# Attention scores of a two-graph tile: the s_i and mask term summed on POOL, one DVE add inside PSUM, and leaky ReLU split between ScalarE and DVE

### What does this kernel compute?

```python
mask = adjacency_matrix.astype(jnp.float32) + jnp.eye(n, dtype=jnp.float32) > 0
for l in range(attn_w.shape[0]):
    si = x @ attn_w[l, :d]
    sj = x @ attn_w[l, d:]
    scores = si[:, :, None] + sj[:, None, :] + attn_b[l]
    scores = jnp.where(scores >= 0, scores, 0.2 * scores)
    scores = jnp.where(mask, scores, -jnp.inf)
    attn = jax.nn.softmax(scores, axis=-1)
    agg = jnp.einsum('bij,bjd->bid', attn, x)
    h = layernorm(x + agg, g1[l], beta1[l])
    ff = jax.nn.gelu(h @ W1[l] + b1[l], approximate=False) @ W2[l] + b2[l]
    x = layernorm(h + ff, g2[l], beta2[l])
```

### What does the change do?

POOL adds s_i and the mask of unit `s` into a new tile `si_off`, after `diag`. DVE adds `si_off` to `ps_s` in place, in one instruction for all four tiles, where it had one instruction for each tile. At the end of ACT's chunk 3 a new ACT instruction takes relu(0.8 t) from `ps_s` into `positive`. DVE then makes `leaky` as 0.2 t + positive; this, the row maximum and the subtraction of it stand at the beginning of DVE's chunk 4 and no longer in its chunk 3. TensorE writes the transposed `h` over `ps_s` after `leaked` and not after `scored`.

```diff
@@ gpsimd @@
                     nc.gpsimd.tensor_tensor(diag[:, :, :], delta[:, :].unsqueeze(1).to_broadcast([P, R, N]),
                                             s_ij[:, s.j % 2, 1, :].unsqueeze(2).to_broadcast([P, R, N]), ALU.mult).then_inc(diag_ready, 1)
+                    pool.wait_ge(off_ready, s.group() + 1)
+                    wait(pool, scored, s.done(1))
+                    nc.gpsimd.tensor_tensor(si_off[:, :, :], off[s.j % TEAM][:, :, :],
+                                            s_ij[:, s.j % 2, 0, :].unsqueeze(2).to_broadcast([P, R, N]), ALU.add).then_inc(si_off_ready, 1)
@@ scalar @@
                         for r in HALVES[1]:
                             nc.scalar.activation(h[:, r, :], u[:, r, :], ACT.Identity, bias=shift[:, LN_U, r:r + 1],
                                                  scale=rstd[:, LN_U, r:r + 1]).then_inc(h_ready, 1)
+                    if c == 3 and s.there():
+
+                        act.wait_ge(scored, s.done(1, 1))
+                        wait(act, leaked, s.done(1))
+                        nc.scalar.activation(positive[:, :, :].rearrange("p r n -> p (r n)"), ps_s[:, 0:R * N], ACT.Relu,
+                                             scale=1.0 - SLOPE).then_inc(positive_ready, 1)
                     if c == 4 and s.there():
 
                         act.wait_ge(shift_ready, s.done(1, 1))
@@ vector @@
                     if c == 3 and s.there():
 
                         dve.wait_ge(spread, s.done(1, 1))
-                        dve.wait_ge(off_ready, s.group() + 1)
-                        for r in range(R):
-                            nc.vector.scalar_tensor_tensor(out=score[:, r, :], in0=ps_s[:, r * N:(r + 1) * N],
-                                                           scalar=s_ij[:, s.j % 2, 0, r:r + 1], in1=off[s.j % TEAM][:, r, :],
-                                                           op0=ALU.add, op1=ALU.add).then_inc(scored, 1)
-                        dve.wait_ge(scored, s.done(R, R))
-                        nc.vector.scalar_tensor_tensor(out=leaky[:, :, :], in0=score[:, :, :], scalar=SLOPE, in1=score[:, :, :],
-                                                       op0=ALU.mult, op1=ALU.max).then_inc(leaked, 1)
+                        dve.wait_ge(si_off_ready, s.done(1, 1))
+                        nc.vector.tensor_tensor(ps_s[:, 0:R * N], ps_s[:, 0:R * N], si_off[:, :, :].rearrange("p r n -> p (r n)"),
+                                                ALU.add).then_inc(scored, 1)
+                    if c == 4 and s.there():
+
+                        dve.wait_ge(positive_ready, s.done(1, 1))
+                        nc.vector.scalar_tensor_tensor(out=leaky[:, :, :], in0=ps_s[:, 0:R * N].rearrange("p (r n) -> p r n", r=R), scalar=SLOPE,
+                                                       in1=positive[:, :, :], op0=ALU.mult, op1=ALU.add).then_inc(leaked, 1)
                         dve.wait_ge(leaked, s.done(1, 1))
                         nc.vector.tensor_reduce(row_max[:, :], leaky[:, :, :], AX_X, ALU.max).then_inc(max_ready, 1)
                         dve.wait_ge(max_ready, s.done(1, 1))
@@ tensor @@
                     if c == 5 and w.there():
 
                         pe.wait_ge(h_ready, w.done(R, R))
-                        wait(pe, scored, upto(s, R))
+                        wait(pe, leaked, upto(s, 1))
                         wait(pe, pt_ready, upto(w, 1))
```

More of the change, by code:

```diff
@@ L160, in gnn_block @@
         diag = sb("diag", [P, R, N])
-        score = sb("score", [P, R, N])
+        si_off = sb("si_off", [P, R, N])
+        positive = sb("positive", [P, R, N])
         leaky = sb("leaky", [P, R, N])
@@ L248, in gnn_block @@
         diag_ready = sem("diag_ready")
+        si_off_ready = sem("si_off_ready")
+        positive_ready = sem("positive_ready")
         spread = sem("spread")
```

### What does the profiler show before the change?

How to read it: one execution, slowest core, us unless ns; L and a number is a source line. 1 busy time by engine, 2 the same in 40 slices (tenths; PEclk the granted TensorE clock), 3 DMA queues, 4 the chain that set the end, 5 groups by cost and what they waited for, 6 DMA issues and landing times.

```text
span 1505.5 us, 26811 instructions
## 1 busy us (share of the span) xinstructions
PE 1338.5 (89%) x8768; PEld 919.1 (61%) x8768; DVE 1292.6 (86%) x3560; ACT 1018.9 (68%) x1677; POOL 780.5 (52%) x627
## 2 busy tenths in 40 slices
PE   5898888887988999898988999899898899999996
PEld 4566666554655766665655666566565576666653
DVE  6788788789998888788999788787999987878865
ACT  3577767776765776767866567768776677676752
POOL 2444645665543554655655345547655456465643
PEclk9999999999999999999999999999999999999998
DMA  7100100011100100001110010001110000000011
GB/s 252 47 1 1 42 1 1 19 53 40 39 22 15 46 2 1 1 22 32 46 42 22 15 39 1 1 1 39 42 40 33 15 15 1 1 1 22 22 37 62
DMA packets 42331, 42.82 MB, mean 28 GB/s; under 512 B 10800, under 2 KB 38480, under 8 KB 42192
## 3 DMA queue, kind: packets, MB, share of 16 engines
q1 hardware_dynamic: 42192, 41.09, 8.8%
HBM read 32.69 MB, written 8.39 MB: 27 GB/s over the span
## 4 chain that ended last, share of the span: by engine, by line
DVE 41%; ACT 23%; issue 21%; PE 8%; POOL 5%; DMA 1%; DVEq 0%; ACTq 0%; SPq 0%; POOLq 0%
DVE act_lo L832 11%; DVE stats L683 6%; DVE dots_junk L710 5%; ACT y L602 4%; ACT act L564 4%; DVE u L733 3%; DVE stage L777 3%; ACT L564 3%; DVE ht L789 3%; ACT L597 3%; POOL rstd L451 3%; PE ps_h L885 2%; ACT u L588 2%; PE ps_f L898 2%; ACT expd L597 2%
## 5 line engine op out<-in xcount | busy, mean ns | idle before, releaser
L885 PE MATMUL ps_h<-ht,w_hi 128*128 128x512 f16 x1536 | 460.6, 382 | 50.0 <-DVE ht L789 44.0
L898 PE MATMUL ps_f<-w_hi,act_hi 128*128 128x256 f16 x1536 | 422.4, 275 | 42.1 <-DVE y L745 42.0
L564 ACT ACTIVATE act<-ps_h,b_f 128x512 f32<-128x512 f32 x384 | 260.6, 679 | 244.0 <-PE ps_h L885 243.0
L898 PE MATMUL ps_f<-w_lo,act_hi 128*128 128x256 f16 x1536 | 421.8, 275 | 0.0
L898 PE MATMUL ps_f<-w_hi,act_lo 128*128 128x256 f16 x1536 | 421.7, 275 | 0.0
L832 DVE SCALAR_TENSOR_TENSOR act_lo<-act,act_hi 128x512 f16<-128x512 f32 x384 | 330.3, 873 | 12.8 <-ACT act_hi L568 8.2
L885 PE MATMUL ps_h<-ht,w_lo 128*128 128x512 f16 x768 | 292.8, 381 | 0.0
L451 POOL TENSOR_TENSOR rstd<-var,half 128x4 f32<-128x4 f32 x128 | 153.8, 1202 | 259.6 <-DVE neg_mean L693 259.6
L568 ACT ACTIVATE act_hi<-act 128x512 f16<-128x512 f32 x384 | 242.0, 630 | 27.4
L885 PEld LDWEIGHTS ps_h<-ht,w_hi 128*128 128x128 f16 x1536 | 148.7, 98 | 159.4 <-ACT act L564 28.2
L490 POOL TENSOR_TENSOR hb<-u,g_r 128x1024 f32<-128x1024 f32 x48 | 130.7, 2722 | 165.7 <-ACT u L588 165.7
(11 more groups left out here) (107 smaller groups left out, 2247.1 us busy)
## 6 DMA issues: line engine op xcount, KB each, us to landing
x_in<-in_x SPq DMA_DIRECT2D x16, 512.0 KB, 4.3
stage<-in_x SPq DMA_DIRECT2D x16, 512.0 KB, 4.0
out<-stage SPq DMA_DIRECT2D x32, 256.0 KB, 2.2
stage<-in_w SPq DMA_DIRECT2D x6, 1024.0 KB, 8.7
adjt_in<-in_adj_t SPq DMA_DIRECT2D x32, 128.0 KB, 2.7
adj_in<-in_adj SPq DMA_DIRECT2D x16, 128.0 KB, 3.9
attn_r<-in_attn_w SPq DMA_DIRECT2D x1, 768.0 KB, 5.1
stage<-in_wl SPq DMA_DIRECT2D x1, 512.0 KB, 4.0
```

The source lines that it names most:

```text
L564: nc.scalar.activation(act32[:, c % RING, :], ps_h[c % 2][:, :], ACT.Gelu, bias=b1_f[:, now.p, c:c + 1], scale=1.0 / (SA * SW)).then_inc(a ...
L885: mm = nc.tensor.matmul(ps_h[c % 2][:, :], a[:, v.p, k, c * P:(c + 1) * P], ht[v.j % 2][:, b, k, :], start=(k == 0 and n == 0), stop=(k == ...
L898: mm = nc.tensor.matmul(ps_f[r // 2][:, r % 2, :], a[:, c % RING, r * P:(r + 1) * P], b[:, v.p, c, :], start=(c == 0 and r % 2 == 0 and n ...
```

### What were the times without the change?

| what | value |
|---|---|
| median of 3 runs | 1510.3 us |
| the profiled execution: own time | 1507.29 us |
| its span in the trace | 1505.5 us |
| mean granted TensorE clock | 0.984 of full |
| TensorE matmuls busy | 1338.5 us (89%) |
| VectorE (DVE) busy | 1292.6 us (86%) |
| ScalarE (ACT) busy | 1018.9 us (68%) |
| GpSimd (POOL) busy | 780.5 us (52%) |
| chain that ended last, shares | DVE 41%, ACT 23%, issue 21%, PE 8%, POOL 5% |
| idle time of DVE before `ht` (L789), until ACT wrote `ht` (L557) | 126.1 us in all |
| `diag` on POOL (L472), 128x256, x48 | 839 ns each |
| `expd` on ACT (L597), 64x256, x96 | 506 ns each (median) |
| an ACT table load ahead of Gelu (L564) that waited for the matmul of L885 | once, 6.0 us |

### What happened to the run time?

Run time went up by 0.85%.

The changed kernel takes 1520.2 us (median of 9 runs, 1517.17 to 1525.07) against 1508.6 us for the kernel before (median of 9 runs, 1502.32 to 1512.88). The ratio is 1.0085 with a 95% interval of 1.0069 to 1.0102, so the change costs 10 to 15 us. The profiled execution of the changed kernel took 1524.48 us, 4 us above the median, and its span is 1522.5 us, 17.0 us longer than that before. That is more than the 11.6 us between the medians, as the profiled execution before lay 1.3 us under its own median.

What follows compares the result with a forecast made beforehand. The prediction took ScalarE to bound a slot's second half; relu and held subtraction start the table load 2.0 us later, times 48 units 95 us, less a little for slack: 1592 us, range 1530 to 1612.

Steps and rivals of the forecast that it cites:

- the table load for the exponential waits for the subtraction: ScalarE, before the exponential: the load stands behind the wait for the subtraction and starts 2.0 us later, 95 us over 48 units.
- ScalarE sets the second half of a slot, and DVE's saving lies off that path: Norm of h to ht: ScalarE has no gap, DVE idles 3.96 us; shortening 0.85 us of adds to 0.45 gives nothing.
- The relu costs 0.45 us: ScalarE after the norm of h: the relu adds 0.45 us, estimated from the 506 ns of a 64x256 exponential.
- The subtraction is held by POOL's product: DVE's subtraction, with two SBUF operands, is held by POOL's product hb, as var was for 1.92 us, and ends at 604.6.
- The sum on POOL: POOL after diag: the sum takes about 0.9 us and falls into idle time of POOL.
- one chain: ScalarE and DVE: leaky, maximum and subtraction begin only after the relu, and exponential and table load wait for them.
- The other side (1495 us): The relu hides too, and DVE's saved time, with var not held, shortens DVE-bound slots by 0.4 us each: 1495 us.
- the milder case (1532 us): The subtraction isn't held, the exponential waits for nothing, and only the relu's 0.45 us remain: 22 us, 1532 us.

### Why was the prediction wrong?

**The outcome in one sentence.** The change made the kernel 0.85% slower (1508.6 to 1520.2 us), and the main cause is the new relu on ScalarE, which stands in the one stretch of a slot in which ScalarE has no gap and at whose end DVE waits for it: 0.28 us in most of the short slots, 8.5 us in 30 of them. The prediction said slower, but 1592 us, and its range began at 1530 us; a change within 1% had a chance of 0.07. The step that failed is that the table load for the exponential waits for the subtraction.

**ScalarE sets the second half of a slot, and DVE's saving lies off that path: right, nearly.** From the norm of h to ht the engine has no gap over about 0.1 us in the slots looked at in both traces. The kernel before with nothing but the relu added at the end of ScalarE's third chunk took 1526.0 us and showed the changed kernel's slot, 27.12 us for 26.84; the same relu in the 3.6 us in which ScalarE waits for POOL left the slot at 26.86 us and the time at 1511.4 us; a second relu in the changed kernel made the slot 27.39 us and the time 1534.0 us. With the relu left out and leaky ReLU back on DVE in its old place, DVE's single add (0.41 us for 0.85 us) only lengthened its idle time before ht from 3.96 to 4.29 us, at a slot of 26.86 us. This kernel took 1503.3 us: a gain of 0.3% (interval of the ratio 0.995 to 0.9989) where the prediction saw none. It doesn't come from the short slots, and what it comes from stays open.

**The relu costs 0.45 us: mis-sized.** It moves the next instruction by 0.27 us. The Trainium skill's page "ScalarE: Activation LUTs" (What ACT_TABLE_LOAD costs) gives an ACTIVATE with immediate scale and bias 186 ns and 0.833 ns an element, and says that back-to-back ones overlap by about 93 ns; as an estimate that is 399 ns for 256 elements and about 306 ns in a row. The traces show less, 362 ns and 0.26 to 0.27 us, and the measurement decides. The prediction had scaled from an exponential of 506 ns, which carries a bias operand, and had charged the whole length where a part of it overlaps the next instruction.

**The subtraction is held by POOL's product: right.** It took 1.51 us and ended 0.28 us after the product; with the relu left out but the later place kept it took 2.55 us, and with POOL made to wait for it 0.42 us. The Trainium skill's page "SBUF — State Buffer" (Who interferes with whom) says that a DVE instruction with two SBUF inputs contends with a GpSimd one that reads SBUF, and that the one that issues first keeps the port to its end; by that rule leaky, with one input in PSUM, and the maximum, with one input, run freely, and the traces agree (0.43 and 0.42 us in the middle of the product). The hold was also shorter than forecast: the product took 2.37 us and not 2.75, since act_lo on DVE, which it met at its start (601.22 to 601.91 against 601.38), is now finished before. The sum on POOL, forecast at 0.9 us, took 0.61 us and added nothing to the short slots.

Before, the subtraction was done 4.0 us ahead of that end (599.87 against 603.91); the later place and the hold used up this slack to 0.16 us, and in no slot to less than 0.08 us. The evidence for the step was one case in which the load before a Gelu started only when a matmul was done, 6.0 us after the instruction before. There the trace has the matmul's wait on an instruction ahead of the load, and on the Gelu itself the wait for its bias; so the case was true of that load and said nothing of this one. In both places the wait that the program states first is the one on the ACTIVATE; no run tested whether the order decides it. The 2.0 us a unit, 95 us in all, shrank to the relu's own 0.27 us. The wrong wait is the larger part: had the load stood behind the subtraction, it would have started 1.12 us later than it did, by an estimate 52 us over the 46 loads. The rest is the sizes of the relu and of the hold.

**The relu and the hold are two paths, not one chain.** The prediction ran relu, leaky, maximum, held subtraction, table load and exponential one behind the other. In the trace they are two paths to the same exponential, ScalarE's own work with the load and DVE's held subtraction, and the later one counts: with the relu the load ends 0.16 us after the subtraction; without it, but with leaky ReLU, maximum and subtraction still at the beginning of DVE's fourth chunk, it ends 0.11 us before. That is why taking the relu out alone saved only 3.6 us of the 8.5 in the short slots, and nothing in the median (1523.2 us), while taking it out together with the later place brought 1503.3 us. So the relu is shown to be enough by itself for the whole loss, and each further relu costs again; but it isn't the only thing in the change that is enough. With the relu left out, the later place kept and POOL's product put behind the subtraction, the short slots are those of before (811.4 for 811.0 us), but the time is 1517.1 us and the long slots, in which groups begin and end, add up to 553.7 for 543.5 us. The reason for that stays open; the hold was moved there to act_lo on DVE (3.45 us for 1.28 us) and not removed. The long slots also turn on whether TensorE's clock falls in them: the same slot took 36.8 us at a mean granted clock of 0.91 and 32.4 us at 1.00. So of the 11.6 us the 8.5 of the short slots are accounted for, and about 3 are not.

**The other side (1495 us) and the milder case (1532 us).** The first needed the relu to hide, and it doesn't. The second, in which only the relu counts, had the outcome but not the reason: its condition was that the subtraction isn't held, and it was held, but behind the load. With 0.27 us instead of 0.45 its own sum is 13 us for 48 units, 1523 us from the 1510.3 us of the first three runs, against 1520.2 us measured.

### What carries over to other kernels?

When work moves from a busy engine to a less busy one, ask in which stretch it lands: the same 0.36 us relu, 48 times, cost 17 us at the end of ScalarE's third chunk and 3 us at the beginning of that chunk, in idle time (7.8 and 0.1 us of it in the 30 short slots). Before a late operand is charged to an engine, look at what the engine does between its last free instruction and the first that needs the operand; here a table load gave a shadow of 1.28 us, as the wait for the late operand stood on the exponential and not ahead of the load. And two delays that end at the same instruction are compared, not added; an experiment that undoes only the larger one shows the smaller.

### What did the runs show of the hardware that was not expected?

A table load of ScalarE runs before the operand of its ACTIVATE is there: it started 1.12 us ahead of the end of the subtraction, and where the load and a held subtraction meet, only the later of the two ends set the exponential (0.01 us after the load in one kernel, 0.14 us after it, 0.03 us behind the subtraction, in another). It also started 0.02 us after the instruction before it ended, and the exponential 0.01 us after the load.

The hold between DVE and POOL goes both ways and changes its victim: POOL's product took 2.75 us where a two-input instruction of DVE still had 0.53 us to run when it started, and 2.37 us where none was running; with 0.08 to 0.15 us of it left, as in 40 slots of the kernel without the relu and with leaky ReLU in its old place, it took 2.35 to 2.37 us, no longer than with none. And the same product held the 0.17 us `var` of DVE for 1.92 us before the change and the 0.43 us `shifted` for 1.51 us after it; when POOL was made to wait for `shifted`, the two `act_lo` behind it took 3.45 us for 1.28 us.
